# A twelve-stage decoder on one core: linear attention by pairs of sequences without bias products, two inputs fetched a stage early, expert shares read in lines of 4 KB

## The edit

The linear attention goes over pairs of sequences in a new order of work, with the bias of keys and values added by VectorE, that of queries by ScalarE, that of the output in the layer norm's copy, and beta added to x by GpSimd at the start. Exponentials are taken of the product plus bias, and elu + 1 is max(min(e^u, 1), u + 1). The share tiles of the experts hold [128, 2, 512]: 64 turns of the queue read 16 rows of 4 KB each, into 6 tiles instead of 8, and four PSUM banks take the sums of two groups at once. The mask is fetched when stage 0 begins, the context tokens when stage 6 begins, both into free columns of the weight buffers, and the first block no longer waits for the transposed context. The diff is cut; the removed body of the linear attention stands above.

```diff
                 if z_out is not None:
                     dve.wait_ge(z_ready[0], (n0 + 2) * GB)
                     for k in range(2):
-                        nc.vector.tensor_copy(z_out[:, bass.ds((n0 + k) * GB, GB), :], z[0][:, k, :, :])
+                        to = z_out[:, bass.ds((n0 + k) * GB, GB), :]
+                        if z_add is None:
+                            nc.vector.tensor_copy(to, z[0][:, k, :, :])
+                        else:
+                            nc.vector.tensor_tensor(to, z[0][:, k, :, :], z_add.unsqueeze(1).to_broadcast([P, GB, P]),
+                                                    ALU.add)

...
-def key_mask(nc, layer, raw, gone, mask):
+def key_mask(nc, layer, raw, gone):
...
-        @block.sync
-        def _(sp):
-            sp.dma_start(raw[:, :], mask.partition_broadcast(P)).then_inc(landed, 16)
-
...
-            dve.wait_ge(landed, 16)
-            nc.vector.tensor_scalar(gone[:, :], raw[:, :], 1e9, -1e9, ALU.mult, ALU.add)
+            nc.vector.tensor_scalar(gone[:, :], raw, 1e9, -1e9, ALU.mult, ALU.add)
...
-    E, GB = 8, 4
-    GROUPS = NB // GB
+
+    E, GB, LONG = 8, 4, 2
+    PASSES = NB // GB // LONG
     CH = 4 * E
-    N = GROUPS * CH
-    RING, TILES = 4, 8
+    N = PASSES * CH * LONG
+    RING, TILES = 4, 6
     with ExitStack() as ctx:
         m = Names(nc, ctx, layer)
-        share = m.sb("share", [P, TILES, 512])
+        share = m.sb("share", [P, TILES, LONG, 512])
...
         def _(sp):
-            for n in range(N):
-                grp, c = divmod(n, CH)
-                wait(sp, h_ready, n - TILES + 1)
-                sp.dma_start(share[:, n % TILES, :],
-                             bass.AP(tensor=scratch.tensor, offset=scratch.offset + c * 16 * NB * P + grp * 512,
-                                     ap=[[NB * P, 16], [0, 8], [1, 512]])
-                             ).then_inc(landed[n % TILES], 16)
+            for i in range(PASSES * CH):
+                p, c = divmod(i, CH)
+                wait(sp, h_ready, LONG * (i - TILES + 1))
+                sp.dma_start(share[:, i % TILES, :, :],
+                             bass.AP(tensor=scratch.tensor, offset=scratch.offset + c * 16 * NB * P + p * LONG * 512,
+                                     ap=[[NB * P, 16], [0, 8], [1, LONG * 512]])
+                             ).then_inc(landed[i % TILES], 16)
...
         @block.vector
         def _(dve):
-            def added(grp):
-                dve.wait_ge(down_done, (grp + 1) * CH)
-                nc.vector.tensor_tensor(x[:, grp * GB:(grp + 1) * GB, :], x[:, grp * GB:(grp + 1) * GB, :],
-                                        Y[grp % 2][:, :].rearrange("p (b d) -> p b d", d=P), ALU.add).then_inc(out_ready, 1)
+            def added(p):
+                dve.wait_ge(down_done, (p + 1) * CH * LONG)
+                for k in range(LONG):
+                    grp = p * LONG + k
+                    nc.vector.tensor_tensor(x[:, grp * GB:(grp + 1) * GB, :], x[:, grp * GB:(grp + 1) * GB, :],
+                                            Y[p % 2][k][:, :].rearrange("p (b d) -> p b d", d=P), ALU.add
+                                            ).then_inc(out_ready, 1)

             for n in range(N):
-                grp, c = divmod(n, CH)
-                dve.wait_ge(landed[n % TILES], 16 * (n // TILES + 1))
+                i, k = divmod(n, LONG)
+                p, c = divmod(i, CH)
+                grp = p * LONG + k
+                dve.wait_ge(landed[i % TILES], 16 * (i // TILES + 1))
                 wait(dve, down_done, n - RING + 1)
                 nc.vector.tensor_tensor(h[:, n % RING, :], valuesT[:, c // E, grp * 512:(grp + 1) * 512],
-                                        share[:, n % TILES, :], ALU.mult).then_inc(h_ready, 1)
-                if c == 5 and grp:
-                    added(grp - 1)
-            added(GROUPS - 1)
+                                        share[:, i % TILES, k, :], ALU.mult).then_inc(h_ready, 1)
+                if c == 3 and k == 1 and p:
+                    added(p - 1)
+            added(PASSES - 1)
...
+    HEADS, DIM, G = 16, 8, 2
+    N, W = NB // G, G * P
...
+            for i in range(4):
+                nc.gpsimd.tensor_tensor(x[:, 4 * i:4 * i + 4, :], x[:, 4 * i:4 * i + 4, :],
+                                        w["beta"].unsqueeze(1).to_broadcast([P, 4, P]), ALU.add).then_inc(shifted, 1)
+            for n in steps:
+                if inside(n):
+                    pool.wait_ge(length_ready, n + 1)
+                    nc.gpsimd.tensor_tensor(length[:, n % 2, :], length[:, n % 2, :], consts["mhalf"][:, 0:G * HEADS],
+                                            ALU.pow).then_inc(root_ready, 1)
+                if inside(n - 2):
+                    pool.wait_ge(spread_ready, n - 1)
+                    nc.gpsimd.tensor_tensor(spread[:, (n - 2) % 4, :], spread[:, (n - 2) % 4, :], consts["mhalf"][:, 0:G],
                                             ALU.pow).then_inc(rstd_ready, 1)
         @block.tensor
         def _(pe):
+            def projections(n):
+                src = aT[:, n * W:(n + 1) * W]
+                wait(pe, uq_ready, n - 1)
+                nc.tensor.matmul(QT[n % 2][:, 0:W], w["q"], src, start=True, stop=True).then_inc(q_full, 1)
+                wait(pe, uv_ready, n - 1)
+                for g in range(G):
+                    last = nc.tensor.matmul(UV[n % 2][:, g * 2 * P:(g + 1) * 2 * P], src[:, part(g)], w["kv"],
+                                            start=True, stop=True)
+                last.then_inc(uv_full, 1)
+
+            for n in steps:
+                if inside(n - 1):
+                    pe.wait_ge(kn_ready, n)
+                    wait(pe, kv_ready, n - 1)
+                    for g in range(G):
+                        last = nc.tensor.matmul(KV[:, part(g)], kn[:, (n - 1) % 2, g, :], uv[:, (n - 1) % 2, g, P:2 * P],
+                                                start=True, stop=True)
+                    last.then_inc(kv_full, 1)
+                if inside(n + 2):
+                    projections(n + 2)
+                if inside(n - 1):
+                    pe.wait_ge(kv_ready, n)
+                    pe.wait_ge(q_ready, n)
+                    wait(pe, att_ready, n - 1)
+                    for g in range(G):
+                        last = nc.tensor.matmul(A[:, part(g)], kv[:, (n - 1) % 2, g, :], q[:, (n - 1) % 2, part(g)],
+                                                start=True, stop=True)
+                    last.then_inc(att_full, 1)
+                    pe.wait_ge(att_ready, n)
+                    wait(pe, y_ready, n - 2)
+                    for g in range(G):
+                        last = nc.tensor.matmul(Y[(n - 1) % 2][:, part(g)], attT[:, (n - 1) % 2, part(g)], w["o"],
+                                                start=True, stop=True)
+                    last.then_inc(y_full, 1)

         @block.scalar
         def _(act):
+            act.wait_ge(bias_ready, 3)
+            for n in steps:
+                if inside(n + 1):
+                    r = (n + 1) % 2
+                    act.wait_ge(q_full, n + 2)
+                    wait(act, q_ready, n)
+                    nc.scalar.activation(eq[:, r, :], QT[r][:, 0:W], ACT.Exp, bias=w["bq"]).then_inc(eq_ready, 1)
+                    nc.scalar.activation(uq[:, r, :], QT[r][:, 0:W], ACT.Identity, bias=bq1[:, :]).then_inc(uq_ready, 1)
+                    act.wait_ge(uv_ready, n + 2)
+                    wait(act, k_ready, n)
+                    nc.scalar.activation(ek[:, r, :, :], uv[:, r, :, 0:P], ACT.Exp, bias=minus_one[:, :]).then_inc(ek_ready, 1)
+                if inside(n - 1):
+                    act.wait_ge(att_full, n)
+                    wait(act, y_full, n - 2)
+                    nc.scalar.copy(attT[:, (n - 1) % 2, :], A[:, 0:W]).then_inc(att_ready, 1)

         @block.vector
         def _(dve):
+            nc.vector.tensor_scalar(bq1[:, :], w["bq"], 1.0, None, ALU.add).then_inc(bias_ready, 1)
+            nc.vector.memset(minus_one[:, :], -1.0).then_inc(bias_ready, 1)
+            nc.vector.tensor_scalar(bkv1[:, 0:P], w["bkv_all"][:, 0:P], 1.0, None, ALU.add).then_inc(bias_ready, 1)
+            nc.vector.tensor_copy(bkv1[:, P:2 * P], w["bkv_all"][:, P:2 * P]).then_inc(bias_ready, 1)
+            dve.wait_ge(bias_ready, 4)
+            for n in steps:
+                if inside(n - 1):
+                    b, r = n - 1, (n - 1) % 2
+                    dve.wait_ge(root_ready, b + 1)
+                    wait(dve, kv_full, b - 1)
+                    nc.vector.tensor_tensor(kn[:, r, :, :].rearrange("p g (h d) -> p (g h) d", d=DIM),
+                                            k[:, r, :, :].rearrange("p g (h d) -> p (g h) d", d=DIM),
+                                            length[:, r, :].unsqueeze(2).to_broadcast([P, G * HEADS, DIM]),
+                                            ALU.mult).then_inc(kn_ready, 1)
+                if inside(n + 1):
```

(196 more changed lines are left out.)

38 lines of the change are left out of this document (2 added, 36 removed).

## The computation

```python
# L3 linear attention, 16 heads of 8; xn is the layer norm of x
q = elu(xn @ Wq + bq) + 1                    # split by heads
k = elu(xn @ Wk + bk) + 1
k = k / sqrt(sum(k * k over a head) + eps)
v = xn @ Wv + bv
att = q @ (k^T v)                            # one 8 x 8 context for each head
y = att @ Wo + bo + xn
x = x + (y - mean(y)) / sqrt(var(y) + eps) * gamma + beta

# L2 feed-forward, output: 8 heads, 8 experts, 64 features each
x = x + sum over head h, expert e of (share[t, h, e] * values[t, h]) @ output_experts[e, h]
```

## Where the time went without the edit

| what | us |
|---|---|
| median of 3 runs | 3242.36 |
| profiled execution, its own time | 3244.76 |
| profiled execution, span in the trace | 3243.0 |
| TensorE / VectorE / ScalarE / GpSimd busy | 2801.7 / 2135.0 / 1184.9 / 1030.6 |
| experts' output product, window | 2313 to 2472 |
| linear attention, window | 2486.5 to 2609.5 |
| first work of the compute engines | 12.9 |
| mean granted TensorE clock of the execution | 0.924 of full speed |

### Profiler output for the unedited kernel

One profiled execution on the slowest core, in us unless ns is written; L12 is line 12 of the kernel. 1 busy time (PEld: TensorE's weight loads), 2 busy tenths in 40 slices (PEclk: granted clock), 3 DMA queues, 4 the chain that ended last, 5 costly groups with the idle time before them and its releaser, 6 DMA issues. The chain is left out here.

```text
span 3243.0 us, 61653 instructions
## 1 busy us (share of the span) xinstructions
PE 2801.7 (86%) x22364; PEld 1974.2 (61%) x22364; DVE 2135.0 (66%) x5280; ACT 1184.9 (37%) x2390; POOL 1030.6 (32%) x1325
## 2 busy tenths in 40 slices
PE   7588497889998989999995799798887888899998
PEld 5366365547886746666884576436785566455555
DVE  3177465248996665555775795698665566588885
ACT  3233132315554422223663464104300133555554
POOL 1167453100002400001553453375202543234441
PEclk9899799899999989999997899799897589899999
DMA  1100000000002043332001000200394000000000
GB/s 47 52 2 2 29 2 2 1 4 1 0 0 83 3 96 97 98 99 84 2 2 73 7 7 2 61 0 1 97 230 95 0 38 2 1 1 1 1 1 14
DMA packets 46351, 108.36 MB, mean 33 GB/s; under 512 B 5632, under 2 KB 10256, under 8 KB 44048
## 3 DMA queue, kind: packets, MB, share of 16 engines
q1 hardware_dynamic: 46096, 104.93, 11.5%
HBM read 99.13 MB, written 5.78 MB: 32 GB/s over the span
## 5 line engine op out<-in xcount | busy, mean ns | idle before, releaser
L3057 POOL TENSOR_TENSOR L3f_spots<-L3f_spots,L3f_value 128x256 bf16<-128x256 bf16 x256 | 168.5, 694 | 262.4 <-DVE L3f_spots L3215 262.4
L3169 ACT ACTIVATE L3f_expd<-L3f_A,L3f_offset 128x512 f32<-128x512 f32 x256 | 161.9, 683 | 135.6 <-PE L3f_A L3077 135.6
L3233 DVE SCALAR_TENSOR_TENSOR L3f_gated<-L3f_B,L3f_expd 128x1024 f32<-128x1024 f32 x128 | 156.6, 1224 | 67.3 <-ACT L3f_expd L3169 58.0
L2139 DVE TENSOR_TENSOR L1f_h<-L1f_gate,L1f_up_ps 128x512 f32<-128x512 f32 x132 | 90.8, 688 | 134.3 <-ACT L1f_gate L2044 115.6
L2012 PEld LDWEIGHTS L1f_y<-weights,L1f_h 128*128 128x128 f32 x1056 | 138.3, 193 | 62.8 <-issue 56.4
L2044 ACT ACTIVATE L1f_gate<-L1f_gate_ps 128x512 f32<-128x512 f32 x132 | 78.8, 597 | 242.6 <-PE L1f_gate_ps L1998 242.5
L2730 PE MATMUL L2f_out_y<-weights,L2f_out_h 128*128 128x128 f32 x1024 | 131.1, 284 | 27.3 <-DVE L2f_out_h L2716 26.7
L3077 PE MATMUL L3f_A<-weights,L3f_simsT 64*128 64x512 f32 x512 | 146.1, 646 | 6.1 <-ACT L3f_expd L3169 6.1
L2730 PEld LDWEIGHTS L2f_out_y<-weights,L2f_out_h 128*128 128x128 f32 x1024 | 121.3, 194 | 37.3 <-DVE L2f_out_h L2716 36.8
L2012 PE MATMUL L1f_y<-weights,L1f_h 128*128 128x128 f32 x1056 | 138.9, 277 | 4.1 <-DVE L1f_h L2150 4.1
L3097 PE MATMUL L3f_W<-ident,L3f_gated 128*128 128x128 f32 x1024 | 141.0, 281 | 1.2 <-DVE L3f_gated L3233 1.2
(11 more groups left out here) (672 smaller groups left out, 7286.4 us busy)
## 6 DMA issues: line engine op xcount, KB each, us to landing
L1f_share<-shares SPq DMA_DIRECT2D x128, 256.0 KB, 3.5
L2f_out_share<-head_shares SPq DMA_DIRECT2D x128, 256.0 KB, 8.1
weights<-in_w_L_ffn SPq DMA_DIRECT2D x1, 6432.0 KB, 17.9
weights<-in_w_L_ffn SPq DMA_DIRECT2D x1, 4644.0 KB, 13.9
head_shares<-L2f_values_turnedw SPq DMA_DIRECT2D x16, 256.0 KB, 5.1
weights<-in_w_L_ffn SPq DMA_DIRECT2D x1, 2837.0 KB, 9.9
weights<-in_w_L_attn SPq DMA_DIRECT2D x1, 2244.5 KB, 8.2
weights<-in_w_L_attn SPq DMA_DIRECT2D x1, 2112.0 KB, 8.5
```

The costliest lines, as they stand in the source:

```text
L2139: v.tensor_tensor(h[:, n % RING, :], gate[:, n % SRING, :], Up[n % 2][:, :], ALU.mult).then_inc(product_ready, 1)
L3057: nc.gpsimd.tensor_tensor(spots[:, g, :, :], spots[:, g, :, :], value[:, g, :].unsqueeze(1).to_broadcast([P, nk, K]), ALU.mult).then_inc(s ...
L3169: nc.scalar.activation(expd[:, p % 2, i, :], A[:, i, :], ACT.Exp, bias=offset[:, b % 2, h:h + 1]).then_inc(exp_ready, 1)
L3233: v.scalar_tensor_tensor(gated[:, p % 2, :, :], B[:, :, :], K + 0.5, expd[:, p % 2, :, :], ALU.is_gt, ALU.mult).then_inc(gated_ready, 1)
```

## Expected

Transfers were taken to bound the experts' output product, and a chain per pair the new linear attention. Savings of 26 (output product), 25 (mask, context), 2 (start) and 16 (linear attention), less 1 (norm), made 68 us: 3174 us, range 3142 to 3198.

## Measured

Change in run time: -2.4%.

The changed kernel took 3164.09 us, the median of 4 runs (3161.9 to 3169.94), against 3242.44 before: a ratio of 0.9758, 95% interval 0.9741 to 0.9775, or 78.35 us less. The two profiled executions differ by a little less, 3243.0 and 3168.1 us of span.

| stage, from fetch to fetch | before, us | after, us | difference |
|---|---|---|---|
| start to stage 1 | 111.7 | 109.2 | -2.5 |
| 1, with the key mask | 234.6 | 228.2 | -6.4 |
| 2 to 6 | 1402.7 | 1403.8 | +1.0 |
| 7, with the context tokens | 295.1 | 280.9 | -14.2 |
| 8, with the experts' output product | 427.9 | 413.5 | -14.4 |

The account below looks back on a forecast made before the run.

Parts of the forecast that it names:

- Linear attention: Stage 9, in pairs without three of seven bias products: 123 us falls to 107, 16 us less.
- The chain: Linear attention's new order, one dependent sequence per pair from key-value products to the next normalized keys: 13.2 us a pair.
- the price of a product: Linear attention on TensorE: 0.79 us for 128 columns, 1.22 for 256, giving about 8 us a pair.
- the clock was said to stay there: Linear attention: clock should stay at 0.50, the 1.2 GHz level, as TensorE waits more.
- That part of the forecast: Linear attention: the power over 32 heads takes perhaps 5.5 us, still beside the chain.
- Experts' output product: Paired experts' output product: transfers in 2 KB lines bound it; 4 KB lines save 26 us, 8 if the rate rises little.
- a rate between 212 and the 359 GB/s of a weight fetch: Experts' share reads: 4 KB lines bring a rate between these two, enough for TensorE to bound.
- the limit that the forecast put at 129 us: Experts' output product bound by TensorE: about 121 us of weight loads plus 8 of start and end, instead of 157.
- Mask and context: Their fetches landed 9.2 and 15.6 us after issue with nothing else running; both waits go away, 25 us.
- Start and norm: Start no longer waits for the transposed context, about 2 us less; adding the bias in the norm costs 1 us.
- The way to slower: Power falls into every pair (13.2 + 5.5 us, stage 165 us) and longer lines bring nothing: 3257 us; chance of slower 0.02.

## Afterwards

### Why the prediction was right on the whole and wrong in two sizes

Half of the gain is the linear attention. With the old function put back, and all else changed, the kernel took 3203.92 us against 3164.09: 39.8 of the 78.35 us. The rest lies in the stages with the experts' output product (14.4), the context (14.2), the mask (6.4) and the start (2.5), by the times at which each stage fetches the next one's weights in the two traces; mask, context and start were not put back one by one. The forecast was 68 us less, 3174 us. The time of 3164.09 lay in its range, but as a sum of errors of both signs, so that the total came so near was partly luck.

- **Linear attention: 16 us were forecast, 39 came; this term was mis-sized.** The chain was seen rightly: keys, key-value products, projections, context products, eviction, output products, VectorE, the next keys. It was priced at 13.2 us a pair, and a pair took 8.76 (mean of five, normalized keys from 2461.87 to 2505.65 us). The step that failed was the price of a product: 0.79 and 1.22 us (8.4 us a pair, entered as about 8) were read where one-row products stood between the others, at 1.2 GHz, and the clock was said to stay there. Without them the clock was 0.64 in the stage's 83 us of attention, and the products followed each other closer, which was the larger part: a turn whose products but the last ran at 0.50 took 9.89 us. Of the 4.4 us between 13.2 and 8.76, 3.3 came at the clock that was forecast and, as an estimate, 1.1 with the higher one. With one-row products of zeros put back into the new order, the clock was 0.50 and the stage went from 98.5 to 146.0 us, longer than before the change (137.9).
- **What the cause is.** The main cause of the gain is that the linear attention's two limits went together, which took its stage from 137.9 to 98.5 us. Neither the order by pairs nor the missing bias products is enough alone. In the old order the limits lay close together: TensorE with its bias products, 7.17 us a sequence, and the loop over VectorE and GpSimd with a power of 2.94 us in each sequence, 6.08 (measured with the bias products left out). In that order, put back into the changed kernel (its stage 137.6 us), leaving the bias products out gave 18 us (119.6), shortening the power to one column 3.7 us (133.9), both 47 us (90.4, at a clock of 0.50, so the higher clock is not needed for it). The change lifts both: the bias leaves TensorE, and the power, 5429 ns for a pair, runs a whole turn ahead. After it VectorE waited for the power only once, 2.8 us for the first keys. That part of the forecast was right.
- **Experts' output product: 26 us were forecast, 14.5 came; this term was mis-sized too.** That the reads bound it was right: VectorE waited 69.9 us for them before and 64.2 after. That lines of 4 KB would bring a rate between 212 and the 359 GB/s of a weight fetch, at which TensorE bounds, was not: the 33.6 MB went at 233 GB/s on the mean and 247 in the middle of the stretch, where 125 us would want 268. With half of the reads left out, the product took 124.9 us with TensorE full, so the limit that the forecast put at 129 us was about right, but the reads kept it out of reach. With longer lines the rate at a like DMA share hardly rose: inside the stretch it was 228 GB/s at a share of 0.97 before and 247 at 1.04 after, 235 and 238 when divided by the share. What rose was the share. The change also lets more be under way, 6 tiles of 512 KB instead of 8 of 256; which of the two raised the share, no run parts. The forecast's own difference was 28 us, from 157 to 129, not the 26 that it entered; the product, from its first read to the next stage, took 158.4 us before and 143.9 after, and 140.9 to 144.8 in the other executions that read all shares.
- **Mask and context: 25 us were forecast, 20.6 came.** The waits went away: the pieces of the context's stage before its attention shrank from 52.8 to 36.6 us. Two things were given back. In the mask's stage the small store that heads the relative bias took 3.9 us to land instead of 1.5, and TensorE waits for what is read back from it. It now starts while the next stage's weights are still under way (fetch at 109.18 us, store at 113.35, the fetch landing after 7.8 us); that this is why is not shown. In the context's stage the rest took 244.4 us instead of 242.4, at a mean clock of 0.97 instead of 0.98.
- **Start and norm.** The start gave 2.5 us for the 2 forecast; adding the output bias in the norm cost 1.1 us (four instructions of 690 ns instead of 424) for the 1 forecast.
- **The way to slower.** The power did not fall into the pairs. Its price was reckoned without the deductions of the sum: 5.5 us in each of eight pairs on top of 107 make 151 us, not 165, so about 3243 us and not 3257.

That a product of one row costs as much as one of 128 can be read in the profile before: 711 ns on the mean for a one-row product of 256 columns and 715 for a full one. The Trainium skill, page "TensorE: Matmul & The Clock Gate", section "Why this matters for your kernels", says the same of a contraction of 32 rows; this trace agrees for one row.

### What to carry to other kernels

In these traces a bias added by a one-row product cost a full product, and the weight loads beside it no longer ran ahead; where the value passes VectorE or ScalarE anyway, add it there. Before taking work off the busiest engine, follow the loop through the other engines with that work removed: here it was almost as long, so one remedy was worth 18 us, the other 4, and the two together 47. Prices of instructions hold for their neighbours and their clock; read them in a stretch that looks like the new one.

### What the runs showed of the hardware

Weight loads beside one-row products: in the old order without bias products, the load for the 256-column projection began 0.21 us ahead of its own product, while the previous product still ran (in order of time; PEld is the weight load):

```profile
2501.07 0.64 PE L2823 MATMUL L3a_Q<-L3a_src,weights 128*128 128x128 f32 x2
...
2501.29 0.55 PEld L2824 LDWEIGHTS L3a_Q<-weights,L3a_src 128*128 128x128 f32 x2
...
2501.50 1.06 PE L2824 MATMUL L3a_Q<-weights,L3a_src 128*128 128x256 f32 x2
```

Behind a one-row product the load and its product begin together, and 256 columns take 1.14 to 1.16 us from start to start instead of 0.85. In the kernel before, at the same clock of 0.50:

```profile
2527.93 0.50 PEld L2823 LDWEIGHTS L3a_Q<-weights,L3a_src 128*128 128x128 f32 x2 [0.22 <-issue]
2527.93 1.22 PE L2823 MATMUL L3a_Q<-weights,L3a_src 128*128 128x256 f32 x2
...
2529.09 1.22 PE L2824 MATMUL L3a_Q<-weights,ones 1*128 1x256 f32 x2
...
2530.24 0.80 PE L2800 MATMUL L3a_Y<-weights,L3a_attT 128*128 128x128 f32 x2
```

The Trainium skill, page "TensorE: Matmul & The Clock Gate", section "The mechanism", says that loads overlap running products "only when row_grp differs" (row_grp names the 32-row strips of the array that an instruction uses), though it also has a load into the background weight buffer pulled ahead. Here full loads ran ahead of full products, by 0.21 us above, and loads did not run ahead at a change between one row and 128. For the first rule the trace does not agree, and the measurement decides.

The granted clock of the linear attention was 0.50 with TensorE busy 103.58 of 123 us before, 0.50 with 96.63 of 131 us in pairs with one-row products, and 0.64 with 41.74 of 83 us in pairs without them. In the old order without bias products it was 0.52 with 53.80 of 105 us, and with the power over one column as well 0.50 with 53.51 of 77 us, so leaving out the one-row products did not raise it by itself. What raised it in the new order was not isolated.

The power on GpSimd goes by the column: 2944 ns for 16 columns, 5429 for 32, 551 for one.
